# A transformer tower on one Trainium2 core: a product moved on TensorE, layernorm statistics and row sums on ScalarE, a fold moved on VectorE

## The chip, the cores and the metric

The kernel runs on one core of a Trainium2 chip. The metric is device time in microseconds (us), the median of the runs. The core has five engines that run side by side, each through its own program in order, and that wait for one another with semaphores: PE (TensorE, matrix products), DVE (VectorE), ACT (ScalarE), POOL (GpSimd) and SP (SyncE, which here only starts transfers).

## The reference, cut to what matters

```python
h = tok(log_dt, Lambda, x, 1024)          # 64 tiles of 128 rows x 1024, float32
h = h + attn(layernorm(h))
h = h + ffn(layernorm(h), W_org, lora_down, lora_up, lora_keys, Wq)

def layernorm(x):                          # eps 1e-05, over the 1024 columns
    m = mean(x); v = var(x)
    return (x - m) / sqrt(v + eps)

def attn(x):                               # by row
    f = rfft(x); corr = irfft(f * conj(f))
    weights, delay = top_k(corr, 6)
    w = softmax(weights)
    return sum_k w[k] * x[(t + delay[k]) % 1024]

def ffn(x, ...):                           # by tile of 128 rows for the mean
    base = x @ W_org.T
    q = mean_rows(x) @ Wq.T
    coeffs = softmax(q @ keys.T / sqrt(128))          # 8 experts
    h = x @ lora_down                                  # 8 x 64 columns
    return base + sum_e coeffs[e] * h[e] @ lora_up[e]
```

## The kernel before, in words

A first stage computes the 64 tiles `k` and writes them to memory (`k_rows`); the diff leaves it alone. Then `tower` works on the tiles in a software pipeline. Step i (in the code `r, u` with i = 2r + u) works on five tiles at once; the offset in `has(r, u, off)` and `upto(eng, name, r, u, off)` says on which. The function `step` of each engine is the order of its work, written out by hand; a loop runs steps 2 to 59, and the steps before and after it are unrolled. No scheduler changes the order.

- Tile i+3: its rows `kt` are loaded, the first layernorm's mean and variance are taken (`stats`, lines 940 to 948: two BN_STATS of 512 columns, one BN_AGGR, two TENSOR_SCALAR, on DVE), POOL makes scale and bias of them (lines 809 and 811), ACT normalises into `xn` (868). DVE folds the even part (`evn` and `fo`, 1013 to 1020), POOL the odd part (821 to 828). ACT rounds the folded rows to fp16 (`fh`, 903), DVE takes the remainder (1060), and a transposing transfer makes `foT`.
- Tile i+2: PE does the forward transform (1130) into `fe`, ACT squares (861), POOL adds the squares (`pw`, 817), ACT and DVE split them into fp16 halves (`ph`, 873 and 990), a transfer transposes them (`pT`), and PE does the backward transform (1138). ACT copies one half of the result (`osb`, 892), DVE adds and subtracts (`cb`, 1029 and 1030) and ranks the lags (1032 to 1050, this ends in `vals_ready`). POOL computes addresses (841) and starts the five gathers of shifted rows (`gb`, 844). ACT starts the weighted sum (`part_sum`, 925) with the rows `kb`.
- Tile i+1: DVE adds the five gathers (958 four times, 962 once, in `gather_sum`), takes the second layernorm's statistics, ACT normalises (`x2n`, 888), PE transposes (1144) into `tr`, ACT and DVE make fp16 halves of it (`xT`, 917 and 1083). DVE sums `tr` over rows (`xsum`, 1086), multiplies by the key matrix (1090) and sums (`sc`, 1094). PE averages `sc` over the partitions (`mean`, 1188, the score product); its maximum and exponential (`soft`, `ex`) are the softmax over the experts.
- Tile i: PE multiplies by `lora_down` (1106, `hps`), DVE scales by the coefficients (`hs`, 997), ACT and DVE split (`hh`, 878 and 1005), a transfer transposes (`hT`). PE computes the base product in eight chunks (1113), the first four ahead of the backward transform, the others behind it, and adds the `lora_up` product (1121).
- Tile i-1: DVE adds the product to the rows (976), SP stores them.

What ties the engines together around the change: on PE the order of a step is forward, down, base 0 to 3, backward, base 4 to 7, transposes, lora up, score product. On SP it is load of `kt`, store of `out`, transposed `pT`, two copies of `kt` into `k_twice` (the gathers' source), transposed `hT`, transposed `foT`, load of `kb`. The load of `kb` waits for `acc0_done`, which line 925 on ACT gives:

```python
                if has(r, u, 3):
                    if has(r, u, 2):
                        sp.wait_ge(S["acc0_done"], init_need)
                    sp.dma_start(kb[:, :], k_rows[bass.ds(row3, H), :]).then_inc(base_loaded[t3], 16)
```

Of the kernel before, what the change touches and what calls it, by code (L numbers as in the profile page):

```python
# [15 lines left out]
P = 128  # L16
# [3 lines left out]
L = 1024  # L20
# [569 lines left out]
def tower(nc, v):  # L590
# [8 lines left out]
    with ExitStack() as ctx:  # L599
# [3 lines left out]
        def sem(name):  # L603
            return ctx.enter_context(nc.semaphore(name))

        u16 = sb("u16", [P, 2, RC, L], F16)
        kt = sb("kt", [P, 2, L])
# [4 lines left out]
        fo = sb("fo", [P, 2, 4, Q])  # L612
# [22 lines left out]
        st = sb("st", [P, 12])  # L635
        mv = sb("mv", [P, 2])
# [34 lines left out]
        down_loaded = sem("down_loaded")  # L671

# [4 lines left out]
        names = ("stats1 rstd1 norm1 xn_ready fold_even even_folded fold_odd1 fold_odd fold_hi fold_lo fold_turned "  # L677
                 "f_done sq_done p_ready p_hi p_lo p_turned i_done o_copied corr_done vals_ready wexp_done "
                 "wf_ready acc0_done x2_ready stats2 rstd2 norm2 x2n_ready t3_done xT_hi xT_lo xsum_ready down_done sc_ready "
# [25 lines left out]
        def upto(eng, name, r, u, off, per=1):  # L705

            sm = S[name]
            if isinstance(r, int):
                if 2 * r + u + off >= 0:
                    eng.wait_ge(sm, per * (2 * r + u + off + 1))  # L710
            else:
                eng.wait_ge(sm, r * (2 * per) + per * (u + off + 1))
# [13 lines left out]
        def _(sp):  # L726
# [70 lines left out]
        def _(pool):  # L797
            G = nc.gpsimd
            G.memset(mean_of[:, :], 1.0 / H).then_inc(const_ready, 1)
            G.memset(mhalf[:, :], -0.5).then_inc(const_ready, 1)  # L800
            G.iota(rowbase[:, :], [[0, 1]], base=0, channel_multiplier=ROW).then_inc(const_ready, 1)
            pool.wait_ge(const_ready, 3)

            def step(r, u):
                a = (u + 3) % 2
                if has(r, u, 3):

                    upto(pool, "stats1", r, u, 3)
# [9 lines left out]
                if has(r, u, 3):  # L818
# [6 lines left out]
                    upto(pool, "fold_lo", r, u, 1)  # L825
                    lo, hi = odd[:, 1:Q + 1], odd[:, HALF - 1:Q - 1:-1]
                    G.tensor_tensor(fo[:, a, 2], lo, hi, ALU.subtract).then_inc(S["fold_odd"], 1)
                    G.tensor_tensor(fo[:, a, 3], lo, hi, ALU.add).then_inc(S["fold_odd"], 1)
# [20 lines left out]
        def _(act):  # L849
            A = nc.scalar.activation  # L850
            def step(r, u):
                if has(r, u, 0):

                    upto(act, "smax_done", r, u, 0)
                    A(ex8[:, :], mean[:, :], ACT.Exp, scale=SCORE, bias=soft[:, 1:2],
                      accum_out=soft[:, 2:3]).then_inc(S["sexp_done"], 1)
# [5 lines left out]
                if has(r, u, 3):  # L862
# [5 lines left out]
                    A(xn[:, :], kt[:, a], ACT.Identity, scale=n1[:, a, 0:1], bias=n1[:, a, 1:2]).then_inc(S["xn_ready"], 1)  # L868
                if has(r, u, 2):

                    upto(act, "p_turned", r, u, 1, 16)
                    upto(act, "p_ready", r, u, 2)
                    A(ph[:, 0], pw[:, :], ACT.Copy).then_inc(S["p_hi"], 1)
                if has(r, u, 0):
# [3 lines left out]
                    A(hh[:, 0], hs[:, :], ACT.Copy).then_inc(S["h_hi"], 1)  # L878
                if at(r, u, -3):

                    act.wait_ge(down_loaded, 16)
                    A(d16[:, 0], down_st, ACT.Copy, scale=scale[:, 1:2]).then_inc(down_hi, 1)
                if has(r, u, 1):
# [5 lines left out]
                if has(r, u, 2):  # L889
                    upto(act, "corr_done", r, u, 1)  # L890
                    upto(act, "i_done", r, u, 2)
                    A(osb[:, :], fe[:, 1, 0:M], ACT.Copy).then_inc(S["o_copied"], 1)
                if at(r, u, -2):

                    act.wait_ge(half_loaded, 32)
                    A(w16[:, 0, WH:IC], half[:, :, :], ACT.Copy, scale=scale[:, 0:1]).then_inc(w_hi, 1)
                if has(r, u, 3):
                    a = (u + 3) % 2

                    upto(act, "fold_turned", r, u, 2, 16)  # L900
# [318 lines left out]
```

## Time and profile before

| | us |
|---|---|
| median of 3 runs | 2292.51 |
| lowest and highest run | 2289.16, 2299.26 |
| the profiled execution, its own time | 2293.98 |
| its span, first to last instruction | 2292.2 |
| PE busy, share of the span | 1905.3 (83%) |
| DVE | 1836.8 (80%) |
| POOL | 888.5 (39%) |
| ACT | 797.8 (35%) |
| TensorE's granted clock, mean | 0.93 |

Busy times are of instructions that compute. The trace gives for each instruction its start, its duration and, in brackets, the idle time of its engine before it and who ended it. The five gathers are issued by POOL and show on DVE as waits for `gb`. The pipeline of `tower` begins at about 274 us of the span.

### The profile page before, as it was taken

Reading aid. Unit: us, or ns where it says so; the run is one execution under the profiler, and the core shown is the slowest. Engines: PE = TensorE matmul, PEld = TensorE weight load, DVE = VectorE, ACT = ScalarE, POOL = GpSimd, SP = SyncE. Lnnn points to the kernel's source line nnn. Section 1 sums busy time; section 2 is a strip of 40 time slices with the busy share of each in tenths; the row PEclk is TensorE's granted clock in tenths of the full one; section 3 lists DMA queues with packets and bytes.
Section 4 is the critical chain, followed back from the end, with each engine's and each line's share of the span. In section 5 each row is a group of like instructions: output and inputs, shape, how many; then the busy total and the mean of one; then the engine's idle time right before and its main releaser. Section 6 shows DMA issues by size and latency. Waiting matters only on the chain.

```text
span 2292.2 us, 31253 instructions
## 1 busy us (share of the span) xinstructions
PE 1905.3 (83%) x9620; PEld 1054.2 (46%) x9620; DVE 1836.8 (80%) x3523; ACT 797.8 (35%) x1435; POOL 888.5 (39%) x913
## 2 busy tenths in 40 slices
PE   0467426999988989999998999999998999999898
PEld 0455313444444444444444444444444444445444
DVE  8999647888888788888887888887888788888874
ACT  6799623222323222322323232222223232232221
POOL 3000033444444434444444444433444444444431
PEclk9998757999999999999999999999999999999999
DMA  5377765666666666666666666666766666666762
GB/s 205 108 222 224 226 204 163 203 205 214 220 204 212 203 198 201 205 208 217 220 210 206 216 200 203 199 202 211 220 210 206 214 198 199 197 211 212 220 184 83
DMA packets 388359, 461.92 MB, mean 202 GB/s; under 512 B 280560, under 2 KB 280944, under 8 KB 388208
## 3 DMA queue, kind: packets, MB, share of 16 engines
q1 hardware_dynamic: 342256, 293.86, 43.9%
q0 software_dynamic: 46080, 167.79, 20.6%
q8 instruction: 10, 0.16, 0.0%
q14 instruction: 13, 0.11, 0.0%
HBM read 260.25 MB, written 134.22 MB: 172 GB/s over the span
## 4 chain that ended last, share of the span: by engine, by line
DMA 25%; DVE 24%; DVEq 20%; issue 9%; POOLq 3%; POOL 3%; PE 2%; ACT 2%; ACTq 0%; SPq 0%
DMA gb<-k_twice,idx 24%; DVEq L959 8%; DVE part_sum L958 5%; DVEq L1008 5%; DVE ph L990 3%; POOLq L842 3%; POOL gb L844 3%; DVE hs L997 2%; DVE m L1032 2%; DVE st L941 2%; DVE evn L1013 2%; DVEq L1036 2%; DVEq L943 2%; DVE cb L1029 1%; DVE fo L1019 1%
## 5 line engine op out<-in xcount | busy, mean ns | idle before, releaser
L1113 PE MATMUL acc<-w,xT 128*128 128x512 f16 x3072 | 683.6, 379 | 0.0
L958 DVE SCALAR_TENSOR_TENSOR part_sum<-gb,wfac,part_sum 128x1024 f32<-128x1024 f32 x256 | 397.2, 1552 | 128.9 <-DMA gb<-k_twice,idx 128.1
L1113 PEld LDWEIGHTS acc<-w,xT 128*128 128x128 f16 x3072 | 300.1, 98 | 349.8
L844 POOL DMA_INDIRECT gb<-k_twice,idx x320 | 307.9, 962 | 154.2 <-issue 154.2
L1106 PE MATMUL hps<-d,xT 128*128 128x512 f16 x1536 | 345.9, 382 | 0.0
L1121 PE MATMUL acc<-u,hT 128*128 128x512 f16 x1536 | 342.2, 379 | 3.6 <-DMA hT<-hh 3.4
L1130 PE MATMUL fe<-fwd,foT 128*128 128x256 f16 x1536 | 262.0, 349 | 63.9 <-DMA foT<-fh 62.8
L1130 PEld LDWEIGHTS fe<-fwd,foT 128*128 128x128 f16 x1536 | 185.7, 124 | 124.5 <-issue 53.7
L1106 PEld LDWEIGHTS hps<-d,xT 128*128 128x128 f16 x1536 | 152.6, 99 | 172.2 <-issue 4.9
L1121 PEld LDWEIGHTS acc<-u,hT 128*128 128x128 f16 x1536 | 148.6, 98 | 174.8 <-DMA hT<-hh 7.7
L841 POOL TENSOR_TENSOR idx<-lag,rowbase 128x5 uint32<-128x5 uint32 x64 | 78.8, 1231 | 371.5 <-DVEq L1051 371.5
L831 POOL TENSOR_TENSOR n<-c,mhalf 128x1 f32<-128x1 f32 x64 | 35.2, 550 | 432.7 <-DVEq L948 432.7
L888 ACT ACTIVATE x2n<-x,n 128x1024 f32<-128x1024 f32 x64 | 79.4, 1241 | 348.5 <-POOL n L833 348.5
L582 PE MATMUL ps_k<-wav,wp 128*128 128x256 f32 x512 | 133.4, 426 | 74.6 <-DVE wp L566 74.6
L1188 PE MATMUL mean<-sc,mean_of 128*128 128x8 f32 x128 | 25.9, 274 | 161.3 <-DVE sc L1094 161.3
L878 ACT ACTIVATE hh<-hs 128x512 f16<-128x512 f32 x64 | 40.3, 630 | 341.4 <-DVE hs L997 341.4
L582 PEld LDWEIGHTS ps_k<-wav,wp 128*128 128x128 f32 x512 | 109.4, 217 | 98.2 <-ACT kst L522 45.3
L861 ACT ACTIVATE sq<-fe 128x1024 f32<-128x1024 f32 x64 | 65.5, 1024 | 240.0 <-PE fe L1130 240.0
L531 ACT ACTIVATE pr<-wb,s2b 128x64 f32<-128x64 f32 x512 | 123.8, 335 | 14.9 <-DVE s2b L548 14.9
L1138 PE MATMUL fe<-inv,pT 128*128 128x258 f16 x768 | 97.8, 277 | 23.5 <-DMA pT<-ph 23.2
L817 POOL TENSOR_TENSOR pw<-sq 128x512 f32<-128x512 f32 x64 | 86.6, 1354 | 70.2 <-ACT sq L861 69.8
L821 POOL TENSOR_TENSOR odd<-xn 128x511 f32<-128x511 f32 x64 | 111.3, 1739 | 2.5 <-ACT xn L868 1.4
(180 smaller groups left out, 2587.6 us busy)
## 6 DMA issues: line engine op xcount, KB each, us to landing
k_twice<-kt SPq DMA_DIRECT2D x128, 512.0 KB, 3.8
k_rows<-kst SPq DMA_DIRECT2D x64, 512.0 KB, 6.3
kt<-k_rows SPq DMA_DIRECT2D x64, 512.0 KB, 8.3
kb<-k_rows SPq DMA_DIRECT2D x64, 512.0 KB, 6.7
out<-x SPq DMA_DIRECT2D x64, 512.0 KB, 8.1
gb<-k_twice,idx POOLq DMA_INDIRECT x320, 10.0
wa<-in_w_re SPq DMA_DIRECT2D x16, 256.0 KB, 2.8
wb<-in_w_im SPq DMA_DIRECT2D x16, 256.0 KB, 3.0
```

The lines of the kernel that those rows point to most:

```text
L531: last = nc.scalar.activation(pr[:, u, j, k], wb[:, u, j], ACT.Copy, scale=s2b[:, u, j, k:k + 1])
L582: last = nc.tensor.matmul(ps[:, j, q * PART:(q + 1) * PART], wp[:, u, j, 2 * q:2 * q + 2].rearrange("p a c -> p (a c)"), wav[:, u, j], sta ...
L821: G.tensor_tensor(odd[:, 1:HALF], xn[:, 1:HALF], xn[:, L - 1:HALF:-1], ALU.subtract)\
L844: G.indirect_dma_start(gb[:, s], None, twice[u % 2], bass.IndirectOffsetOnAxis(ap=idx[:, s:s + 1], axis=0)).then_inc(gathered[s], 16)
L958: stt(part_sum[:, :], gb[:, s], wf[:, t, s:s + 1], part_sum[:, :], ALU.mult, ALU.add)
L959: dve.drain()
L1008: dve.drain()
L1106: m = mm(hps[:, :], x[:, a, c], d16[:, b, c], start=first, stop=last)
L1113: m = mm(acc[:, o], x[:, a, c], w16[:, b, c, o * 512:(o + 1) * 512], start=c == 0 and (a, b) == (0, 0), stop=False, skip_group_check=True)
L1121: m = mm(acc[:, o], hT[:, a, c], u16[:, b, c, o * 512:(o + 1) * 512], start=False, stop=c == RC - 1 and a == 1, skip_group_check=True)
L1130: m = mm(fe[:, part // 2, (part % 2) * Q:(part % 2 + 1) * Q], foT[:, a, 2 * part + c], fwd[:, b, 2 * part + c], start=c == 0 and (a, b) == ...
L1138: m = mm(fe[:, part, 0:MS], pT[:, a, 2 * part + c], inv[:, b, 2 * part + c], start=c == 0 and (a, b) == (0, 0), stop=c == 1 and a == 1)
```

## The change

- PE: the score product of tile i now stands behind the forward product of step i and ahead of the down product; it stood at the end of step i-1. The base product is cut after chunk 1 (`BACK_AT = 2`), not after chunk 3, for the backward product. The transposes wait for `xT_lo` (2 per tile) and no longer for `xsum_ready`.
- ACT: row sums of `tr` come from the accumulator output of the copy into `xT`, which is cut into eight pieces of 128 columns. The first layernorm's sums come from two passes with accumulator output (a Copy for the row sum, a Square with the negated mean as bias), at the start of the step. The Exp of the coefficients moves behind `xn`; `fh` and `osb` move ahead of `x2n`.
- POOL: makes the negated mean, the variance and the eps of the two sums in three small instructions.
- DVE: loses the first layernorm's `stats` and the sum of `tr`; the even fold moves from behind the second layernorm's statistics to between the fourth and the last gathered sum; the maximum of the scores moves between the second and the third gathered sum; `xT`'s remainder is taken in two halves of 512 columns.
- The `up` matrix gets a buffer of its own, `up_st`, and is loaded and converted a step earlier; `fo` has one buffer, not two.

```diff
@@ SP, at the start of tower
-            step(-1, 0)
-            sp.wait_ge(w_lo, 1)
-            sp.dma_start(half[:, :, :], up.rearrange("(c p) o -> p c o", p=P)).then_inc(half_loaded, 16)
-            steps(sp, step, FIRST + 2)
+            sp.dma_start(up_st[:, :, :], up.rearrange("(c p) o -> p c o", p=P)).then_inc(up_loaded, 16)
+            steps(sp, step, FIRST + 1)
@@ POOL
                 if has(r, u, 3):
+                    upto(pool, "row_sum", r, u, 3)
+                    G.tensor_tensor(c1[:, a, 1:2], rows1[:, 0:1], per[:, 0:1], ALU.mult).then_inc(S["mean1"], 1)
+                    upto(pool, "row_squares", r, u, 3)
+                    G.tensor_tensor(share[:, :], rows1[:, 1:2], per[:, 1:2], ALU.mult)
+                    pool.drain()
+                    G.tensor_tensor(c1[:, a, 0:1], share[:, :], per[:, 2:3], ALU.add).then_inc(S["stats1"], 1)
                     upto(pool, "stats1", r, u, 3)
                     G.tensor_tensor(n1[:, a, 0:1], c1[:, a, 0:1], mhalf[:, :], ALU.pow).then_inc(S["rstd1"], 1)
...
@@ ACT
-                if has(r, u, 0):
-                    upto(act, "smax_done", r, u, 0)
-                    A(ex8[:, :], mean[:, :], ACT.Exp, scale=SCORE, bias=soft[:, 1:2],
-                      accum_out=soft[:, 2:3]).then_inc(S["sexp_done"], 1)
+                if has(r, u, 3):
+                    a = (u + 3) % 2
+                    dma_upto(act, k_loaded, r, u, 3)
+                    A(swept[:, :], kt[:, a], ACT.Copy, accum_out=rows1[:, 0:1]).then_inc(S["row_sum"], 1)
+                    upto(act, "mean1", r, u, 3)
+                    A(swept[:, :], kt[:, a], ACT.Square, bias=c1[:, a, 1:2], accum_out=rows1[:, 1:2])\
+                        .then_inc(S["row_squares"], 1)
...
-                    A(xT[:, t, 0].rearrange("p c h -> p (c h)"), tr[:, :, :].rearrange("p a b -> p (a b)"), ACT.Copy)\
-                        .then_inc(S["xT_hi"], 1)
+                    upto(act, "sc_ready", r, u, 0)
+                    for b in range(2):
+                        for c in range(4 * b, 4 * b + 4):
+                            last = A(xT[:, t, 0, c], tr[:, b, (c % 4) * P:(c % 4 + 1) * P], ACT.Copy,
+                                     accum_out=xsum[:, c:c + 1])
+                        last.then_inc(S["xT_hi"], 1)
@@ DVE
-                if has(r, u, 3):
-                    a = (u + 3) % 2
-                    dma_upto(dve, k_loaded, r, u, 3)
-                    stats(kt[:, a], st, mv, c1[:, a], "stats1")
...
-                    V.tensor_reduce(xsum[:, :], tr[:, :, :].rearrange("p a (c h) -> p (a c) h", h=P), axis=AX, op=ALU.add)\
-                        .then_inc(S["xsum_ready"], 1)
@@ PE
                 if has(r, u, 0):
                     upto(pe, "hs_ready", r, u, -1)
-                    upto(pe, "xT_lo", r, u, 0)
+                    upto(pe, "sc_ready", r, u, 0)
+                    mm(mean[:, :], mean_of[:, :], sc[:, :], start=True, stop=True).then_inc(S["mean_done"], 1)
+                    upto(pe, "xT_lo", r, u, 0, 2)
                     down_product(x).then_inc(S["down_done"], 1)
...
-                if has(r, u, 1):
-                    upto(pe, "smax_done", r, u, 0)
-                    upto(pe, "sexp_done", r, u, 0)
-                    upto(pe, "sc_ready", r, u, 1)
-                    mm(mean[:, :], mean_of[:, :], sc[:, :], start=True, stop=True).then_inc(S["mean_done"], 1)
-            BACK_AT = 4
+            BACK_AT = 2
```

The order on DVE, from the gathered sums to the ranking, in one step of the loop. `part_sum<-gb` and `x<-gb` are the gathered sums, `evn` and `fo` the even fold, `cb` the correlation. Before:

```order
411 L958 SCALAR_TENSOR_TENSOR part_sum<-gb,wfac,part_sum 128x1024 x2
412 L990 TENSOR_TENSOR ph<-pw,ph 128x512
413 L958 SCALAR_TENSOR_TENSOR part_sum<-gb,wfac,part_sum 128x1024
414 L997 SCALAR_TENSOR_TENSOR hs<-hps,soft,ex 128x512
415 L958 SCALAR_TENSOR_TENSOR part_sum<-gb,wfac,part_sum 128x1024
416 L1005 TENSOR_TENSOR hh<-hs,hh 128x512
417 L962 SCALAR_TENSOR_TENSOR x<-gb,wfac,part_sum 128x1024
```

and in the changed kernel:

```order
377 L977 SCALAR_TENSOR_TENSOR part_sum<-gb,wfac,part_sum 128x1024 x2
378 L997 TENSOR_REDUCE soft<-mean 128x1
379 L953 TENSOR_SCALAR soft<-soft 128x1
380 L977 SCALAR_TENSOR_TENSOR part_sum<-gb,wfac,part_sum 128x1024
381 L1004 RECIPROCAL soft<-soft 128x1
382 L1007 TENSOR_TENSOR ph<-pw,ph 128x512
383 L977 SCALAR_TENSOR_TENSOR part_sum<-gb,wfac,part_sum 128x1024
384 L1014 SCALAR_TENSOR_TENSOR hs<-hps,soft,ex 128x512
385 L1020 TENSOR_TENSOR evn<-xn 128x511
386 L1021 COPY evn<-xn 128x2
387 L1026 TENSOR_TENSOR fo<-evn 128x256
388 L1027 TENSOR_TENSOR fo<-evn 128x256
```

The split of the power, `ph`, has moved behind the third gathered sum, three small instructions for the softmax stand among the sums, and the even fold stands ahead of the last sum.

The order on POOL between one tile's gathers and the power sum `pw` of the next step. Before:

```order
76 L844 DMA gb<-k_twice,idx 128x1024 x5
77 L712 REGISTER_ALU
78 L809 TENSOR_TENSOR n<-c,mhalf 128x1
79 L811 TENSOR_TENSOR n<-c,n 128x1
80 L817 TENSOR_TENSOR pw<-sq 128x512
```

and in the changed kernel:

```order
97 L854 DMA gb<-k_twice,idx 128x1024 x5
98 L716 REGISTER_ALU
99 L813 TENSOR_TENSOR c<-rows,per 128x1
100 L815 TENSOR_TENSOR share<-rows,per 128x1
101 L817 TENSOR_TENSOR c<-share,per 128x1
102 L819 TENSOR_TENSOR n<-c,mhalf 128x1
103 L821 TENSOR_TENSOR n<-c,n 128x1
104 L827 TENSOR_TENSOR pw<-sq 128x512
```

Three small instructions have come between the gathers and the power sum, the first of which ACT's Square waits for.

## Rows read from the trace of the kernel before

**Rows 1.** The chain that ended last, shares of the span by engine, then by line

```profile
DMA 25%; DVE 24%; DVEq 20%; issue 9%; POOLq 3%; POOL 3%; PE 2%; ACT 2%; ACTq 0%; SPq 0%
DMA gb<-k_twice,idx 24%; DVEq L959 8%; DVE part_sum L958 5%; DVEq L1008 5%; DVE ph L990 3%; POOLq L842 3%; POOL gb L844 3%; DVE hs L997 2%; DVE m L1032 2%; DVE st L941 2%; DVE evn L1013 2%; DVEq L1036 2%; DVEq L943 2%; DVE cb L1029 1%; DVE fo L1019 1%
```

**Rows 2.** Transfer of `pT` by its line: count, first and last start, landing

```profile
L753 SPq DMA_TRANSPOSE pT<-ph x56: 1247/1262/1363, 528.4 to 2195.2; - x56
...
DMA to landing us min/median/max: 3.0/3.1/3.9
```

**Rows 3.** Timeline of one step: start us, duration us, instruction

```profile
1118.80 0.21 DVE L1050 SCALAR_TENSOR_TENSOR val<-own,m,keep 128x2 f32<-128x2 f32 x1
1121.61 1.05 POOL L844 DMA_INDIRECT gb<-k_twice,idx  x1 [1.20 <-issue]
1122.78 0.67 SPq L779 DMA_DIRECT2D kb<-k_rows  x1
1126.71 0.94 POOL L844 DMA_INDIRECT gb<-k_twice,idx  x1 [0.30 <-issue]
1128.74 1.28 DVE L958 SCALAR_TENSOR_TENSOR part_sum<-gb,wfac,part_sum 128x1024 f32<-128x1024 f32 x1 [0.20 <-DMA gb<-k_twice,idx]
1131.48 1.29 DVE L958 SCALAR_TENSOR_TENSOR part_sum<-gb,wfac,part_sum 128x1024 f32<-128x1024 f32 x1 [1.46 <-DMA gb<-k_twice,idx]
1136.97 1.28 DVE L958 SCALAR_TENSOR_TENSOR part_sum<-gb,wfac,part_sum 128x1024 f32<-128x1024 f32 x1
1144.72 0.43 DVE L1029 TENSOR_TENSOR cb<-fe,osb 128x257 f32<-128x257 f32 x1 [0.67 <-ACT osb L892]
1148.48 0.22 DVE L1050 SCALAR_TENSOR_TENSOR val<-own,m,keep 128x2 f32<-128x2 f32 x1
```

**Rows 4.** The chain that ended last, a gather of the next step

```profile
1153.88 10.74 DMA gb<-k_twice,idx
```

**Rows 5.** Waits of the steps from 528.4 to 2195.2 us: total us, times, longest

```profile
PE mean L1188 <- DVE sc L1094: 131.6, 55, 2.9
```

**Rows 6.** Groups by line, 900 to 1200 us: count, busy us, mean ns, idle

```profile
L917 ACT ACTIVATE xT<-tr 128x1024 f16<-128x1024 f32 x10 | 10.0, 1002 | 0.0
L1086 DVE TENSOR_REDUCE xsum<-tr 128x8 f32<-128x1024 f32 x10 | 12.1, 1214 | 0.0
L941 DVE BATCH_NORM_STATS2 st<-kt 128x6 f32<-128x512 f32 x10 | 6.8, 683 | 0.0
L903 ACT ACTIVATE fh<-fo 128x1024 f16<-128x1024 f32 x10 | 10.4, 1045 | 0.0
L907 ACT ACTIVATE e<-val,nv 128x6 f32<-128x6 f32 x10 | 3.0, 300 | 31.3 <-DVEq L1051 31.3
L907 ACT ACTIVATION_READ_ACCUMULATOR e<-val,nv 128x1 f32 x10 | 1.9, 187 | 0.0
L817 POOL TENSOR_TENSOR pw<-sq 128x512 f32<-128x512 f32 x10 | 12.8, 1282 | 6.5 <-ACT sq L861 6.5
L809 POOL TENSOR_TENSOR n<-c,mhalf 128x1 f32<-128x1 f32 x10 | 5.7, 568 | 7.4 <-DVEq L948 7.4
```

**Rows 7.** One small POOL instruction, 56 times: min, median, max ns

```profile
L811 POOL TENSOR_TENSOR n<-c,n x56: 183/184/1252, 521.6 to 2189.3; 128x1 f32<-128x1 f32 x56
```

**Rows 8.** Transfers from 1119 to 1149 us, 40 slices: busy tenths

```profile
DMA  0004999979999999999999990000059998900000
```

**Rows 9.** PE's timeline of one step at full granted clock

```profile
1229.51 1.49 PE L1138 MATMUL fe<-inv,pT 128*128 128x258 f16 x12
1230.84 5.34 PE L1113 MATMUL acc<-w,xT 128*128 128x512 f16 x24
1236.02 1.04 PE L1144 MATMUL tr<-ident,x2n 128*128 128x128 f32 x8
1236.89 5.34 PE L1121 MATMUL acc<-u,hT 128*128 128x512 f16 x24
...
1276.51 2.79 PE L1130 MATMUL fe<-fwd,foT 128*128 128x256 f16 x24 [0.22 <-DMA foT<-fh]
```

More of the change, by code:

```diff
@@ L634, in tower @@
         soft = sb("soft", [P, 4])
-        st = sb("st", [P, 12])
-        mv = sb("mv", [P, 2])
+        swept = sb("swept", [P, L], F16)
+        rows1 = sb("rows1", [P, 2])
+        share = sb("share", [P, 1])
+        per = sb("per", [P, 3])
         st2 = sb("st2", [P, 12])
@@ L703, in has, with upto @@
             return not isinstance(r, int) or 0 <= 2 * r + u + off < NT
-        def upto(eng, name, r, u, off, per=1):
+        def upto(eng, name, r, u, off, per=1, short=0):
             sm = S[name]
@@ L868, in step @@
                     A(xn[:, :], kt[:, a], ACT.Identity, scale=n1[:, a, 0:1], bias=n1[:, a, 1:2]).then_inc(S["xn_ready"], 1)
+                if has(r, u, 0):
+                    upto(act, "smax_done", r, u, 0)
+                    A(ex8[:, :], mean[:, :], ACT.Exp, scale=SCORE, bias=soft[:, 1:2],
+                      accum_out=soft[:, 2:3]).then_inc(S["sexp_done"], 1)
                 if has(r, u, 2):
@@ L878, in step @@
                     A(hh[:, 0], hs[:, :], ACT.Copy).then_inc(S["h_hi"], 1)
+                if has(r, u, 3):
+                    a = (u + 3) % 2
+                    upto(act, "fold_turned", r, u, 2, 16)
+                    upto(act, "fold_odd", r, u, 3, 2)
+                    upto(act, "even_folded", r, u, 3)
+                    A(fh[:, 0], fo[:, :, :].rearrange("p a b -> p (a b)"), ACT.Copy).then_inc(S["fold_hi"], 1)
+                if has(r, u, 2):
+                    upto(act, "corr_done", r, u, 1)
+                    upto(act, "i_done", r, u, 2)
+                    A(osb[:, :], fe[:, 1, 0:M], ACT.Copy).then_inc(S["o_copied"], 1)
                 if at(r, u, -3):
@@ L882, in step @@
                     A(d16[:, 0], down_st, ACT.Copy, scale=scale[:, 1:2]).then_inc(down_hi, 1)
+                if at(r, u, -2):
+                    act.wait_ge(half_loaded, 32)
+                    A(w16[:, 0, WH:IC], half[:, :, :], ACT.Copy, scale=scale[:, 0:1]).then_inc(w_hi, 1)
+                    act.wait_ge(up_loaded, 16)
+                    A(u16[:, 0], up_st[:, :, :], ACT.Copy, scale=scale[:, 2:3]).then_inc(up_hi, 1)
                 if has(r, u, 1):
@@ L965, in step @@
             def step(r, u):
+                if has(r, u, -1):
+                    upto(dve, "acc_done", r, u, -1)
+                    t = (u - 1) % 2
+                    stt(x2[:, t], acc[:, :, :].rearrange("p a b -> p (a b)"), scale[:, 3:4], x2[:, t],
+                        ALU.mult, ALU.add).then_inc(S["out_ready"], 1)
+                if has(r, u, 1):
+                    upto(dve, "acc0_done", r, u, 1)
+                    gather_sum(r, u, (0, 1))
                 if has(r, u, 0):
```

114 lines of the change are left out of this document (46 added, 68 removed).

## The prediction

> **What bounds the kernel now.** I read the page's chain of waits first [rows 1]. It runs through DVE and its queue (44%), through the gathers `gb` (24%) and hardly through PE (2%), although PE has the largest busy share. So the step is a loop of DVE's ranking, POOL's gathers and DVE's sums. Its length: 56 steps began their `pT` between 528.4 and 2195.2 us [rows 2], which makes 1666.8/55 = 30.3 us a step.
>
> One step in order [rows 3]. Call v the end of the ranking, 1119.0. POOL issues the first gather at v+2.6 and has issued the last at v+8.65. The first arrives at v+9.7 and the second at v+12.5; there DVE stops waiting, for the last time but one. From 1131.48 it works through to 1148.70, the next v, with one pause of 0.67 for `osb`: 17.2 us of work. 12.5 + 17.2 = 29.7. In the next step the third gather is the one waited for, 10.74 us behind its issue at 1153.88 [rows 4], so at v+15.9. The transfers are the reason: they are at 8 or 9 tenths of all engines without a break from slice 8 to slice 23, v+6 to v+18, the five gathers among `kb`, `kt` and `out` [rows 8].
>
> PE waits 131.6/55 = 2.4 us a step for the score product [rows 5]. That wait looks like the prize and is not the bound.
>
> **The change part by part.**
>
> *DVE's removed work: worth nothing by itself.* The statistics of `kt` (two BN_STATS at 0.68 us, some 2.0 us with the aggregate and the drains) and the sum of `tr` (1.21) [rows 6] are 3.2 us a step. Both lie between v and the second gather, where DVE then waits 0.20 + 1.46 us [rows 3]. With both gone it waits longer. Their cover is the gathers' flight; if the gathers come earlier, the 3.2 us are what lets DVE use it.
>
> *DVE's order.* `osb` ahead of `x2n` takes away the 0.67 us. The softmax's maximum (two small ones, 0.33) and the reciprocal (0.15) now stand behind the second gather. The even fold was in the chain and stays in it. From the second gather to the next v: 17.2 - 0.67 + 0.33 + 0.15 = 17.0 us. From the fourth sum on it was 1148.70 - 1136.97 = 11.7; less 0.67 and with `hs` (0.75 and its 0.2 of queue) it is 12.0 us.
>
> *The gathers: earlier.* `kb` was issued at 1122.78, v+3.8, and `kt` behind it. `kb` waits for the weighted sum on ACT, which now stands behind eight pieces, not one, and behind transposes that come later (below). Eight pieces: the trace has no copy of 128 columns with accumulator. The bounds: 8 x 0.30 = 2.4 us, the whole time of the small Exp of 6 columns with its read, and 8 x (0.30 + 0.19) = 3.9 with the read counted behind it; I take 3.0, since the read starts inside the Exp. It was 1.00 [rows 6]. With the transposes' end at about v+1, the pieces end at v+4.1, `part_sum` (1.24) at v+5.4, and `kb` is issued at v+5.5, 1.7 us later. The first gathers run alone so much longer. The transfers' total is the same, so the last gather still lands at about v+17; the second moves from v+12.5 to about v+9.5 and the third from v+15.0 or 15.9 to v+12.5, by estimate from 1.5 us for a gather alone and twice that when shared (eight transfers of 0.5 MB in the 12 us of rows 8). By gathers alone the step would be: third gather 12.5, its sum 1.4, reciprocal and `p` 1.1, then 12.0: 27.0 us.
>
> *The new chain ACT and POOL: the bound I expect.* POOL is in its gathers until v+8.65. Then: negated mean, held by a DVE sum, to 9.1; Square on ACT, to 10.5 (1.04 for 1024 columns as `fh`, 0.09 for a pointer bias, 0.19 for the read); share and eps, 0.2 each with drains, to 11.2; pow 0.57; product 0.2; to 12.2; `pw` 1.28 alone [rows 6] and about 2.2 if a DVE sum runs beside it, to 14.0; Exp and `ph` on ACT, to 14.9. DVE takes the remainder of `p` at v+15.0, not at 13.6 as the gathers would allow. With it 1.1 us, then 12.0: the next v is 28.1 us behind the last. **I forecast 28.1 us a step.**
>
> The small POOL instructions are where this can miss. The same one takes 183 ns or up to 1252 [rows 7], long when DVE runs a sum. The Trainium skill (GPSIMD Engine Reference, Specifications) says that GpSimd shares its SBUF interfaces with VectorE and contends with DVE instructions that have two SBUF inputs. By that rule the removed DVE work, which has one input, is the kind that never held POOL up; the gathered sums stay. The trace agrees, with the 183 and 1252 ns, and so the rule feeds a rival below.
>
> *PE.* At full granted clock a step costs, start to start: forward 2.63, four blocks of 24 at 5.18 (1230.84 to 1236.02), backward 1.33, transposes 0.87, score 0.4: 26.0 us [rows 9]. It must wait for `pT`: 15.0 + 1.1 + 3.1 landing [rows 2] = v+19.2, then backward 1.33, six chunks 7.8, transposes 0.9: v+29.2, 1.1 us behind the next v. That is the v+1 used above, so the pieces fit. PE then idles some 2 us a step ahead of the backward product, no longer ahead of the score product. Cutting base after chunk 1 costs nothing while `pT` is the later one.
>
> *ACT.* It gains 1.15 + 1.3 + 2.0 = 4.5 us of work a step on 9. It waits for others most of the step, so it costs only inside the chain above. The Trainium skill (ScalarE: Activation LUTs, Rules for kernel authors) says to do adds and products on VectorE, not on ScalarE, as VectorE is faster per element. That speaks against the change; here the row is 1.24 us for two BN_STATS starts against about 2.5 for two passes, and the difference is paid by an engine that is idle. By that page's figures (186 ns + 0.833 ns a column, 93 ns of overlap) eight pieces take an estimated 1.6 us and the sum would change by nothing, for POOL's gathers end later.
>
> *SP.* The order is kept. `hT` is issued behind the copies, at v+22, lands at v+27; `lora_up` needs it at v+29. `foT` is issued at v+1.4 and lands at v+5.7; the forward product comes at v+6.5. Nothing.
>
> *Start and end.* The first steps load and convert `up` earlier, by a wait less on SP; at the end two tiles run unpipelined and the eight pieces are 2 us longer each. I take +3 us, between -5 and +8.
>
> **Sum.** 30.3 - 28.1 = 2.2 us a step by 60 steps = 132 us; 2294.0 - 132 + 3 = **2165 us**, against the profiled execution. The median of the runs is 1.5 us lower, well inside the range.
>
> **Rivals.**
>
> *PE is the bound.* If the pieces are cheaper and POOL's small instructions meet no sum (each at 0.18), `p` is ready at v+13.6 and the step is 27.0, or 26.0 if the gathers gain more. For it: PE's 26.0 is near, and a PE without a pause keeps the granted clock, now 0.93. Against: the POOL chain above. At 26.7 us: 2294 - 216 + 3 = 2081.
>
> *The gathers keep their times.* If `kb` and `kt` do not delay, or `pT` and `out` take the freed share, the second gather stays at v+12.5 and the third at v+15.0 to 15.9: 12.5 + 17.0 = 29.5, or 15.9 + 14.5 = 30.4. For it: all the bytes are the same and the engines of the transfers are full [rows 8]. Against: it is the order in which they start that changes. At 30.0: 2294 - 18 + 3 = 2279.
>
> *POOL is held four times: slower.* The place is POOL's four small instructions ahead of `pw`. If each is held by a two-input DVE instruction at 1.25 instead of 0.18 [rows 7], they add 4.3 us, of which 1.0 is in my sum: `p` at v+18.3, the step 31.4 us, 2294 + 66 + 3 = 2363. It decides from `p` at v+17.2 on. For it: the sums fill most of v+8 to v+14. Against: DVE has gaps there, as it waits for gathers.
>
> **How the numbers follow.** My forecast (27.5 to 29.0 us a step, 2129 to 2219) gets 0.55, PE as bound 0.13, unchanged gathers 0.18, the slower one 0.08, and 0.06 is for what I did not see, such as a later `foT` or a half clock behind a pause. The range, 2095 to 2275, takes in the forecast, the nearer half of the first rival and most of the second. About 0.5% is what a measurement of this kernel can tell from no change. Faster by more than that: 0.55 + 0.13 + 0.10 + 0.03 = 0.81; within: 0.08 of the second rival and 0.01 = 0.09; slower: 0.10.
>
> **What would show it.** Right: steps of about 28 us; DVE waiting for `ph` or for gathers ahead of the third sum; PE's pause ahead of the backward product and none ahead of the score product; `kb` issued at v+5 or later; the second gather by v+10. Wrong: gathers at v+12.5 still; small POOL instructions at 1 us each; `pT` no longer waited for; a step above 29.5 or below 27.

## The result, and the profile of the changed kernel

The changed kernel takes 2579.25 us, the median of 4 runs (2575.25 to 2585.70), beside 2293.10 for the kernel before on the same chip (2289.16 to 2299.26): 1.1248 times as long, 95% interval 1.1212 to 1.1284. It is 12.5% slower; the forecast was 2165 us, with a range to 2275.

The page of the changed kernel: busy times, the chain that ended last, and two groups by line.

```profile
PE 1932.1 (75%) x9620; PEld 1058.7 (41%) x9620; DVE 1614.4 (62%) x3200; ACT 1022.3 (40%) x2651; POOL 898.0 (35%) x1108
...
issue 34%; DVEq 15%; POOL 12%; DVE 11%; PE 6%; ACT 5%; POOLq 4%; DMA 2%; ACTq 0%; SPq 0%
...
L1145 PE MATMUL fe<-inv,pT 128*128 128x258 f16 x768 | 174.0, 416 | 464.8 <-DMA pT<-ph 464.8
...
L817 POOL TENSOR_TENSOR c<-share,per 128x1 f32<-128x1 f32 x64 | 12.1, 189 | 510.8 <-issue 510.5
```

DVE is 222 us less busy than before, as intended, and nothing was gained by it. In place of the gathers' 24% [rows 1] the chain has 34% of "issue": an engine stood still and waited for nothing that the profile names. The last line says where. The small instruction that adds eps is busy 12.1 us in all, and POOL idles 510.8 us ahead of it, 8.0 us each time.

The waits of the changed kernel from 600 to 2400 us (us in total, times, longest).

```profile
POOL c L817 <- issue: 423.8, 51, 10.1
PEld fe L1145 <- issue: 392.5, 51, 9.4
ACT xn L880 <- POOL n L821: 388.2, 51, 9.3
PE fe L1145 <- DMA pT<-ph: 368.8, 51, 9.0
DVE soft L1004 <- ACT ex L884: 338.1, 51, 7.0
```

One stall is seen four times: POOL waits 8.3 us a step, ACT waits 7.6 for POOL, DVE 6.6 for ACT, PE 7.2 for `pT`. On PE the wait for the score product, 2.4 us a step [rows 5], is gone and this one has come.

A timeline of one step of the changed kernel (start, duration, instruction, idle time before it).

```profile
1197.14 0.22 DVE L1061 SCALAR_TENSOR_TENSOR val<-own,m,keep 128x2 f32<-128x2 f32 x1
...
1204.63 0.94 POOL L854 DMA_INDIRECT gb<-k_twice,idx  x1 [0.30 <-issue]
1205.58 0.21 POOL L813 TENSOR_TENSOR c<-rows,per 128x1 f32<-128x1 f32 x1
1205.82 1.15 ACT L867 ACTIVATE swept<-kt,c 128x1024 f16<-128x1024 f32 x1 [0.64 <-POOL c L813]
...
1207.14 0.19 POOL L815 TENSOR_TENSOR share<-rows,per 128x1 f32<-128x1 f32 x1 [1.35 <-ACT swept L867]
...
1216.35 0.19 POOL L817 TENSOR_TENSOR c<-share,per 128x1 f32<-128x1 f32 x1 [9.02 <-issue]
...
1217.48 1.27 POOL L827 TENSOR_TENSOR pw<-sq 128x512 f32<-128x512 f32 x1
...
1219.52 1.09 DVE L1007 TENSOR_TENSOR ph<-pw,ph 128x512 f16<-128x512 f32 x1 [0.35 <-ACT ph L890]
...
1223.91 2.74 PE L1145 MATMUL fe<-inv,pT 128*128 128x258 f16 x12 [7.45 <-DMA pT<-ph]
...
1232.68 0.22 DVE L1061 SCALAR_TENSOR_TENSOR val<-own,m,keep 128x2 f32<-128x2 f32 x1
```

With v = 1197.36, the end of the ranking, `share` is done at v+10.0 (the working of the prediction has share and eps, together, at v+11.2). Then POOL stands for 9.02 us. The only thing between the two lines of the program is `pool.drain()`, put there so that the second instruction reads a finished `share`, and the trace has it as an instruction of POOL's queue (count: ns minimum/median/maximum, first and last start).

```profile
L816 POOLq DRAIN  x57: 7787/8795/10222, 502.6 to 2474.3; - x57
```

From there all is late by about 7: `ph` ends at v+23.3 (forecast 16.1), `pT` is there at v+26.5 (19.2), and the next v comes 12.3 us behind the end of `ph` (12.0). The steps are 35.1 us long, where 28.1 were forecast: 58 starts of `pT` from 515.9 to 2517.3 us, 2001.4/57. The sum of the prediction with 35.1 in it, 2294.0 + 4.8 x 60 + 3 = 2585 us, is the profiled execution's own time of 2585.70 us.

The kernel before has a drain on POOL too, behind `idx`, and no gather is in flight there. Its trace has it so.

```profile
L842 POOLq DRAIN  x58: 685/1685/1694, 511.7 to 2238.8; - x58
```

So the theory, called D: a drain on POOL waits until the gathers that POOL itself has issued have landed. The last one was issued at 1204.63, and `c` starts 11.7 us later. The gathers of the changed kernel land like this behind the start of their issue (minimum/median/maximum): first all of them, then the one issued at 1204.63, with the drain behind it.

```profile
DMA to landing us min/median/max: 6.1/8.5/12.4
...
L854 POOL DMA_INDIRECT gb<-k_twice,idx x1: 937/937/937, 1204.6 to 1204.6; - x1
DMA to landing us min/median/max: 11.4/11.4/11.4
...
L816 POOLq DRAIN  x1: 9157/9157/9157, 1207.1 to 1207.1; - x1
```

That gather has landed at 1216.0, and the drain ends at 1216.26. It is so for all 62 drains of the trace that have gathers ahead of them: each ends 0.25 us (0.245 to 0.255) behind the landing of the last gather, though the drains themselves last up to 10.2 us and differ by microseconds.

Two rivals remain to be ruled out. One is that every drain of POOL costs much, whatever is in flight. The other is that it waits for all transfers of the core. Against the second speaks the same trace: at the end of 40 of the 41 drains between 600 and 2050 us the store `out`, which SP has issued, has not landed yet.

### The profile page after: what moved, and what is told of

It is laid out like the page before. It is cut to its first block, busy times and chain, and to the rows that moved or that the text cites. A ratio compares the mean times of both kernels' runs of the same rounds, so it can differ in the third digit from the quotient of the medians.

```text
span 2583.9 us, 32262 instructions
## 1 busy us (share of the span) xinstructions
PE 1932.1 (75%) x9620; PEld 1058.7 (41%) x9620; DVE 1614.4 (62%) x3200; ACT 1022.3 (40%) x2651; POOL 898.0 (35%) x1108
## 4 chain that ended last, share of the span: by engine, by line
issue 34%; DVEq 15%; POOL 12%; DVE 11%; PE 6%; ACT 5%; POOLq 4%; DMA 2%; ACTq 0%; SPq 0%
POOL gb L854 9%; PE acc L1120 4%; DVEq L1035 4%; DVEq L978 3%; DVE ph L1007 3%; POOLq L852 3%; DVEq L1022 2%; ACT xn L880 2%; DVE m L1043 1%; DVE st L960 1%; ACT ph L890 1%; DVEq L1047 1%; POOL n L819 1%; POOLq L816 1%; DVEq L962 1%
## 5 line engine op out<-in xcount | busy, mean ns | idle before, releaser
L1120 PE MATMUL acc<-w,xT 128*128 128x512 f16 x3072 | 735.6, 399 | 0.0
L1145 PE MATMUL fe<-inv,pT 128*128 128x258 f16 x768 | 174.0, 416 | 464.8 <-DMA pT<-ph 464.8
L977 DVE SCALAR_TENSOR_TENSOR part_sum<-gb,wfac,part_sum 128x1024 f32<-128x1024 f32 x256 | 356.6, 1393 | 49.0 <-DMA gb<-k_twice,idx 44.5
L1145 PEld LDWEIGHTS fe<-inv,pT 128*128 128x128 f16 x768 | 104.6, 142 | 534.8 <-issue 494.1
L880 ACT ACTIVATE xn<-kt,n 128x1024 f32<-128x1024 f32 x64 | 79.4, 1241 | 468.7 <-POOL n L821 468.7
L1137 PE MATMUL fe<-fwd,foT 128*128 128x256 f16 x1536 | 184.0, 278 | 56.3 <-DMA foT<-fh 56.2
L935 ACT ACTIVATE xT<-tr 128x128 f16<-128x128 f32 x512 | 133.1, 291 | 177.1 <-PE acc L1120 172.7
L1094 DVE TENSOR_TENSOR xT<-tr,xT 128x512 f16<-128x512 f32 x128 | 88.5, 692 | 171.2 <-ACT xT L935 171.1
L1137 PEld LDWEIGHTS fe<-fwd,foT 128*128 128x128 f16 x1536 | 151.7, 100 | 93.4 <-issue 55.1
L817 POOL TENSOR_TENSOR c<-share,per 128x1 f32<-128x1 f32 x64 | 12.1, 189 | 510.8 <-issue 510.5
L989 DVE SCALAR_TENSOR_TENSOR x<-acc,scale,x 128x1024 f32<-128x1024 f32 x64 | 82.2, 1284 | 124.7 <-PE acc L1128 124.7
```

The lines of the kernel that those rows point to most:

```text
L935: last = A(xT[:, t, 0, c], tr[:, b, (c % 4) * P:(c % 4 + 1) * P], ACT.Copy, accum_out=xsum[:, c:c + 1])
L977: stt(part_sum[:, :], gb[:, s], wf[:, t, s:s + 1], part_sum[:, :], ALU.mult, ALU.add)
L1094: V.tensor_tensor(xT[:, t, 1, 4 * b:4 * b + 4].rearrange("p c h -> p (c h)"), tr[:, b], xT[:, t, 0, 4 * b:4 * b + 4].rearrange("p c h -> p ...
L1120: m = mm(acc[:, o], x[:, a, c], w16[:, b, c, o * 512:(o + 1) * 512], start=c == 0 and (a, b) == (0, 0), stop=False, skip_group_check=True)
L1137: m = mm(fe[:, part // 2, (part % 2) * Q:(part % 2 + 1) * Q], foT[:, a, 2 * part + c], fwd[:, b, 2 * part + c], start=c == 0 and (a, b) == ...
L1145: m = mm(fe[:, part, 0:MS], pT[:, a, 2 * part + c], inv[:, b, 2 * part + c], start=c == 0 and (a, b) == (0, 0), stop=c == 1 and a == 1)
```

## The experiments

Ratios are to the kernel before, run beside each on the same chip; the brackets are 95% intervals.

### The drain replaced by a semaphore

```diff
-                    G.tensor_tensor(share[:, :], rows1[:, 1:2], per[:, 1:2], ALU.mult)
-                    pool.drain()
+                    G.tensor_tensor(share[:, :], rows1[:, 1:2], per[:, 1:2], ALU.mult).then_inc(S["share1"], 1)
+                    upto(pool, "share1", r, u, 3)
```

> The changed kernel with one edit: POOL's drain between the share and the eps is replaced by a semaphore of its own that the share gives and the eps waits for. Theory D (a POOL drain waits until the gathers that POOL has issued have landed, and that hold is the loss): the eps follows the share within 0.3 us, POOL's 8 to 10 us pause in each step is gone, and the step falls from 35.2 us to the 28.1 of the prediction, the kernel to about 2165 us (2100 to 2275). Rival C (the chain Copy, mean, Square, variance through ACT and POOL is too long in itself): the pause only moves, and the kernel stays above 2450 us.

2245.83 us, ratio 0.9786 (0.9767 to 0.9804). This one line turns +12.5% into -2.1%. The steps are 29.6 us, not the 28.1 of the forecast. The timeline of one step, itself 30.0 us long, shows which part of the forecast remains off (v is 1211.08).

```profile
1210.87 0.21 DVE L1061 SCALAR_TENSOR_TENSOR val<-own,m,keep 128x2 f32<-128x2 f32 x1
...
1215.83 0.35 SPq L783 DMA_DIRECT2D kb<-k_rows  x1
...
1220.73 1.28 DVE L977 SCALAR_TENSOR_TENSOR part_sum<-gb,wfac,part_sum 128x1024 f32<-128x1024 f32 x1 [1.99 <-DMA gb<-k_twice,idx]
...
1221.29 0.78 POOL L815 TENSOR_TENSOR share<-rows,per 128x1 f32<-128x1 f32 x1 [1.35 <-ACT swept L867]
1222.14 0.19 POOL L817 TENSOR_TENSOR c<-share,per 128x1 f32<-128x1 f32 x1
...
1222.65 1.28 DVE L977 SCALAR_TENSOR_TENSOR part_sum<-gb,wfac,part_sum 128x1024 f32<-128x1024 f32 x1 [0.63 <-DMA gb<-k_twice,idx]
...
1223.94 1.27 POOL L827 TENSOR_TENSOR pw<-sq 128x512 f32<-128x512 f32 x1
...
1225.61 2.07 DVE L977 SCALAR_TENSOR_TENSOR part_sum<-gb,wfac,part_sum 128x1024 f32<-128x1024 f32 x1 [1.20 <-DMA gb<-k_twice,idx]
...
1227.84 0.98 DVE L1007 TENSOR_TENSOR ph<-pw,ph 128x512 f16<-128x512 f32 x1
```

The chain of ACT and POOL is now as forecast: `pw` ends at v+14.1 (14.0). The gathers are not: DVE waits for them until v+9.6, 11.6 and 14.5, where the forecast had 9.5 for the second and 12.5 for the third. The third sum then takes 2.07 us beside POOL's `odd` and `fo`, not 1.4. So DVE comes to `ph` at v+16.8, not 15.0, and the step is that much too long: 28.1 + 1.8 = 29.9. Over all steps the end of `ph` is at v+17.4 in the median, 1.3 us behind the forecast's 16.1; with the 12.3 us that follow, that gives 29.7, against 29.6 measured.

### A drain put into the kernel before, gathers in flight

```diff
                     G.tensor_tensor(n1[:, a, 1:2], c1[:, a, 1:2], n1[:, a, 0:1], ALU.mult).then_inc(S["norm1"], 1)
+                    pool.drain()
```

> The kernel before with one drain added on POOL, behind the first layernorm's scale and shift and ahead of the power sum, while the gathers fly. Theory D: the drain lasts until the last gather has landed, some 6 to 8 us, the power sum and with it the transposed power come about 6.5 us later; some 3 us of that are hidden ahead of PE's backward product, DVE holds its sums back for the whole of it, so the step grows by 4 to 6.5 us and the kernel goes to 2530 to 2690 us. Rival C, and the rival that a drain costs only its own short time: no change, 2293 within 1%.

2646.03 us, ratio 1.1535 (1.1515 to 1.1554). The drain in its trace:

```profile
L812 POOLq DRAIN  x56: 8022/8589/10208, 512.5 to 2497.4; - x56
```

Nothing else of the change is in this kernel, and it is slower than the change is. The drain alone is enough. It too ends 0.25 us behind the landing of the last gather, all 62 times.

### The same drain where the gathers have landed

```diff
                     G.tensor_tensor(n2[:, 1:2], c2[:, 1:2], n2[:, 0:1], ALU.mult).then_inc(S["norm2"], 1)
+                    pool.drain()
```

> The kernel before with the same added drain at another place: behind the second layernorm's scale and shift, when all five gathers have landed and the next are not issued. Theory D: the drain is short, under 0.5 us, and nothing changes: 2293 within 0.5%. A rival by which any drain on POOL costs microseconds: as much slower as with the other place.

2326.90 us, ratio 1.0138 (1.0121 to 1.0155). The drain:

```profile
L834 POOLq DRAIN  x59: 712/721/731, 507.2 to 2296.0; - x59
```

0.72 us against 8.6: that settles D against the first rival, that a drain costs much anywhere. It also speaks against the second: copies and `hT` of SP were in flight at the start and at the end of every one of these drains. But "under 0.5 us" was missed, and "no change" is missed by 1.4%, and the new drain's own 0.72 us is not where it comes from: the drain behind `idx` has become shorter in turn, 1.27 us in the median, so the first gather is issued about 0.4 us earlier than before. What is late is `foT`, whose transfer is issued shortly ahead of the gathers. Its landing in the kernel before, and then in this one:

```profile
L773 SPq DMA_TRANSPOSE foT<-fh x57: 1317/1844/2080, 513.0 to 2210.8; - x57
...
DMA to landing us min/median/max: 4.3/4.3/5.9
```

```profile
L773 SPq DMA_TRANSPOSE foT<-fh x57: 1317/1849/2052, 514.4 to 2248.8; - x57
...
DMA to landing us min/median/max: 4.3/6.0/6.7
```

PE waits for it 80.3/48 = 1.7 us a step (`PE fe L1131 <- DMA foT<-fh: 80.3, 48, 2.4`), where the kernel before waits 8.2 us in 50 steps, and the steps are 30.9 us, not 30.3. The two go together in every trace that shows them. In the four kernels with an added drain (the changed one too) the drain behind `idx` takes 1.27 us and `foT` lands in 6.0 to 6.2 us in the median. In the kernels without one that drain takes 1.68 to 1.69 us, and `foT` lands in 4.3 wherever the trace has its landing. That gathers which start 0.4 us earlier delay `foT` is read from this; it was not tried by itself.

### The change with its drain, and two loads moved

The loads of `kb` and `kt` are issued behind `pT`, away from the gathers (the diff stands below, with the loads moved in the changed kernel without a drain). If D holds, the drain gets shorter because the gathers land earlier.

```diff
+                if has(r, u, 2):
...
+                    sp.dma_start(kb[:, :], k_rows[bass.ds(row2, H), :]).then_inc(base_loaded[t2], 16)
...
-                if has(r, u, 3):
...
-                    sp.dma_start(kb[:, :], k_rows[bass.ds(row3, H), :]).then_inc(base_loaded[t3], 16)
```

> The changed kernel as it was measured, with its drain, and only the loads of kb and kt moved behind pT. It tells what the drain waits for. If it waits until the gathers have landed (theory D), it gets shorter as they land earlier: from 8.8 us in the median to between 5.8 and 7.5, the step from 35.1 to 32.5 to 34 us, the kernel to 2410 to 2510 us. Rival: the drain has a length of its own (the making of the gathers' descriptors, or a fixed time behind an issue), which the loads do not touch: 8.8 us still, and 2579 us within 1%.

2468.90 us, ratio 1.0755 (1.0737 to 1.0773), inside what D gives. The steps are 33.3 us. The drain and the gathers' landing:

```profile
L815 POOLq DRAIN  x56: 5182/7020/7772, 525.9 to 2362.2; - x56
...
DMA to landing us min/median/max: 6.0/8.0/10.0
```

Its median has gone from 8.8 to 7.0 us with no line on POOL changed, as the longest landing went from 12.4 to 10.0. The drain follows the last gather closely here too: that gather lands 11.0 us behind its issue in the median of the changed kernel and 9.2 here, and the drain ends 0.25 us behind it, all 62 times. A length of the drain's own, which was the rival of this experiment, would not have moved.

### Statistics of the first layernorm back on DVE

```diff
-                    G.tensor_tensor(share[:, :], rows1[:, 1:2], per[:, 1:2], ALU.mult)
-                    pool.drain()
...
-                    A(swept[:, :], kt[:, a], ACT.Copy, accum_out=rows1[:, 0:1]).then_inc(S["row_sum"], 1)
...
+                if has(r, u, 3):
+                    a = (u + 3) % 2
+                    dma_upto(dve, k_loaded, r, u, 3)
+                    stats(kt[:, a], st, mv, c1[:, a], "stats1")
```

POOL's three small instructions, its drain and ACT's two passes over `kt` are out; DVE's statistics stand behind the update of `out`, as before.

> The changed kernel with the first layernorm's statistics back on DVE (behind the update of the output rows, ahead of the first gathered sum), so without the two ACT passes, the three small POOL instructions and the drain. Theory D: the loss is gone here too, the step is 27 to 29 us, the kernel 2080 to 2230 us; the 2.0 us of DVE time lie under the gathers' flight. Rival P (the other parts, the score product behind the forward product or the eight pieces, are what costs): it stays above 2400 us.

2307.00 us, ratio 1.0049 (1.0032 to 1.0065): a miss. All the rest of the change, with neither drain nor passes on ACT, is slightly slower than the kernel before. Against the first experiment (0.9786) the statistics on ACT are worth 2.7%. DVE's waits for gathers (600 to 2100 us), first with statistics on ACT, then on DVE:

```profile
DVE part_sum L977 <- DMA gb<-k_twice,idx: 111.4, 101, 2.9
```

```profile
DVE part_sum L966 <- DMA gb<-k_twice,idx: 11.5, 15, 1.4
```

The cover under which DVE's statistics were free, 2.2 us a step, is used up here. The prediction had said what follows then: if the gathers come earlier, this work is what lets DVE use it.

### The lighter DVE in the kernel before

```diff
-                V.bn_stats(st_[:, 0:6], src[:, 0:512])
-                V.bn_stats(st_[:, 6:12], src[:, 512:1024])
+                V.bn_stats(st_[:, 0:6], src[:, 0:512:k])
+                V.bn_stats(st_[:, 6:12], src[:, 512:1024:k])
...
+                        V.tensor_copy(xsum[:, 0:1], tr[:, 0, 0:1]).then_inc(S["xsum_ready"], 1)
```

In the loop k is 8, and the copy of one column stands in place of the sum of `tr`. The kernel leaves out most of the statistics and of the row sums, so its output is not that of the reference; it serves for its time alone.

> The kernel before, with two pieces of DVE work left out in the loop: the first layernorm's statistics are taken of every eighth column, and the sum of tr over rows is replaced by the copy of one column; some 2.2 us of DVE time a step. My step 'removed DVE work between the ranking and the second gather is worth nothing by itself': 2293 within 1%. The rival, that each microsecond of DVE counts: 2293 less 60 times 2.2 = 2160 us.

2285.46 us, ratio 0.9970 (0.9958 to 0.9982). DVE's waits for gathers, in the kernel before and then here:

```profile
DVE part_sum L958 <- DMA gb<-k_twice,idx: 96.1, 90, 3.1
```

```profile
DVE part_sum L959 <- DMA gb<-k_twice,idx: 189.8, 102, 3.5
```

Work is gone from DVE, 93.7 us more of waiting have come in 1500 us, and the time moves by 0.3%. "Worth nothing by itself" held, and with it that PE's wait for the score product was not the bound: that wait fell from 120.2 to 69.8 us, and PE's wait for `foT` rose from 8.2 to 57.4.

### The base product cut at four again

```diff
-            BACK_AT = 2
+            BACK_AT = 4
```

> The changed kernel with the semaphore, and the base product cut behind chunk 3 again (BACK_AT = 4). PE waits for pT with the cut behind chunk 1, 2.7 us a step in the first experiment; two more chunks (2.6 us) ahead of the backward product fill that wait. So by my step 'the cut costs nothing while pT is the later one' the kernel is the same within 0.7%. A rival by which the early backward product is a part of the gain: slower by 1 to 3%.

Against the kernel without drain, only the cut is undone. 2289.52 us, ratio 0.9988 (0.9977 to 1.0000): 2% slower than with the cut at two, where I expected the same. The waits for gathers go from 111.4 to 257.2 us. Its timeline (v is 1200.70):

```profile
1200.49 0.21 DVE L1061 SCALAR_TENSOR_TENSOR val<-own,m,keep 128x2 f32<-128x2 f32 x1
...
1204.37 0.71 SPq L783 DMA_DIRECT2D kb<-k_rows  x1
...
1210.57 1.28 DVE L977 SCALAR_TENSOR_TENSOR part_sum<-gb,wfac,part_sum 128x1024 f32<-128x1024 f32 x1 [3.13 <-DMA gb<-k_twice,idx]
...
1213.59 1.90 DVE L977 SCALAR_TENSOR_TENSOR part_sum<-gb,wfac,part_sum 128x1024 f32<-128x1024 f32 x1 [1.73 <-DMA gb<-k_twice,idx]
```

PE is done earlier relative to the ranking, so `kb` is issued at v+3.7 and not v+4.75, and the second gather waited for comes at v+12.9, not v+11.6. In the median over all steps `kb` is issued at v+3.8 against v+5.9, and the third gather lands at v+15.4 against v+13.9. This gave the theory called G: what sets the gathers' arrival is which transfers start beside them.

### The two loads moved away from the gathers

```diff
-                if has(r, u, 4):
...
-                    sp.dma_start(kt[:, t4], k_rows[bass.ds(row4, H), :]).then_inc(k_loaded[t4], 16)
...
                                  ph[:, :, :].rearrange("p a f -> p (a f)"), transpose=True).then_inc(S["p_turned"], 16)
+                if has(r, u, 2):
+                    if has(r, u, 1):
+                        sp.wait_ge(S["acc0_done"], init_need)
+                    sp.dma_start(kb[:, :], k_rows[bass.ds(row2, H), :]).then_inc(base_loaded[t2], 16)
+                if has(r, u, 4):
...
+                    sp.dma_start(kt[:, t4], k_rows[bass.ds(row4, H), :]).then_inc(k_loaded[t4], 16)
...
-                    sp.dma_start(kb[:, :], k_rows[bass.ds(row3, H), :]).then_inc(base_loaded[t3], 16)
```

In the kernel without drain:

> The changed kernel with the semaphore (as in the first experiment), and on SP the loads of kb and kt moved from ahead of and behind the step's end to behind the transposed power pT, so that only out shares the transfers with the gathers. Theory G (with the drain gone, the gathers' arrival sets the sums again, because kb and kt share the transfers with them): the third gather comes at about v+12.5 instead of v+14.6, the step falls from 29.6 to 27.5 to 28.5 us, the kernel to 2120 to 2180 us. Rival W (DVE's work and POOL's chain set the step, not the arrival): 2245 within 1%.

2215.26 us, ratio 0.9659 (0.9635 to 0.9683); steps of 29.3 us. The direction is right, the size smaller than expected (2120 to 2180).

The same move in the kernel before:

```diff
+                    sp.dma_start(kb[:, :], k_rows[bass.ds(row2, H), :]).then_inc(base_loaded[t2], 16)
...
-                    sp.dma_start(kb[:, :], k_rows[bass.ds(row3, H), :]).then_inc(base_loaded[t3], 16)
```

> The kernel before with the same two loads moved behind pT and nothing else. Theory G: the second gather comes earlier than v+12.5 here too, until DVE's own work without waits, 26.4 us of a step of 29.7, is reached with the score product's 0.5: a step of 28 to 29 us, 2150 to 2220 us. Rival W: 2293 within 1%.

2241.82 us, ratio 0.9781 (0.9757 to 0.9805). The wait for gathers falls from 96.1 to 21.9 us (`DVE part_sum L957 <- DMA gb<-k_twice,idx: 21.9, 36, 1.5`). Again the direction is right and the size smaller than expected (2150 to 2220); the steps are 29.4 us. One move on SP gives the kernel before as much as the whole change without its drain.

### The cut at four, loads moved

```diff
-            BACK_AT = 2
+            BACK_AT = 4
```

> The changed kernel with the semaphore and the late loads, and the base product cut behind chunk 3. With the loads in their old place this cut made the kernel 2289 us instead of 2246. Theory G says how: PE ends its transposes 2 us earlier against the ranking, part_sum and with it kb start 1 us earlier and take the transfers from the gathers. With kb and kt behind pT that way is closed, so the cut should now cost nothing: 2215 us within 0.7%. Rival (the early backward product itself is the gain): 2255 to 2265 us, the same 2% as before.

2211.72 us, ratio 0.9625 (0.9607 to 0.9642), the fastest of all. With `kb` and `kt` out of the gathers' way the cut at two, worth 2% above, is worth nothing: the intervals, 0.9607 to 0.9642 and 0.9635 to 0.9683, overlap. That speaks for G: the cut acted through the time at which `kb` starts. The granted clock is 0.968 on the mean, the highest of all kernels.

### The row sums back on DVE, loads moved

```diff
-                        for c in range(4 * b, 4 * b + 4):
-                            last = A(xT[:, t, 0, c], tr[:, b, (c % 4) * P:(c % 4 + 1) * P], ACT.Copy,
-                                     accum_out=xsum[:, c:c + 1])
+                        A(xT[:, t, 0, 4 * b:4 * b + 4].rearrange("p c h -> p (c h)"), tr[:, b], ACT.Copy)\
+                            .then_inc(S["xT_hi"], 1)
...
+                    V.tensor_reduce(xsum[:, :], tr[:, :, :].rearrange("p a (c h) -> p (a c) h", h=P), axis=AX, op=ALU.add)\
+                        .then_inc(S["xsum_ready"], 1)
```

> The changed kernel with the semaphore and the late loads, and the row sums of tr back on DVE: xT's first half is two copies of 512 columns on ACT without accumulator, and DVE sums tr (1.2 us). DVE waits 1.6 us a step for xT's pieces and 1.8 for PE's update of the output rows ahead of the gathered sums, so the 1.2 us fit into these waits: 2215 us within 0.7%. The rival, that the row sums on ACT are a part of the gain: slower by 1% or more.

2218.88 us, ratio 0.9653 (0.9636 to 0.9669), the same as with the row sums on ACT (0.9659). With the loads moved, the eight pieces on ACT gain nothing.

## Why the prediction was wrong

**The step that failed** is a term in the chain of ACT and POOL: "share and eps, 0.2 each with drains, to 11.2". From the end of the Square the term was 0.7 us, and in the step shown it took 9.5, to v+19.2: 8.8 us too little, all of it the drain, which took 9.16 us there. The term took a drain for a fraction of a microsecond; the runs show that on POOL it lasts until the last of the engine's own gathers has landed. The Square had ended 0.8 us early, at v+9.7, and `pw` ran alone in 1.27 us, where some 1.8 were counted; 7.2 us reached the end of `ph`, and 7.0 the step. The term was sized by drains of other places, and not by what POOL had in flight when this one starts, though the same paragraph has POOL in its gathers until v+8.65. No rival had it: the slower one, "POOL is held four times", put 4.3 us on the small instructions. The small instructions themselves were not held in the changed kernel's step. In the step shown of the first experiment two of them were, by 0.6 to 0.7 us each (`share` at 0.78 beside a gathered sum). That is the size of the contention there; the Trainium skill (GPSIMD Engine Reference, Specifications) says that GpSimd contends with DVE instructions of two SBUF inputs, and the trace agrees, with 0.78 against 0.19 us.

**The gathers' arrivals** were mis-sized too, which only costs with the drain gone: in the step shown the second came at v+11.6, not v+9.5, and the third at v+14.5, not v+12.5. In the median the third lands at v+15.5 in the kernel before and at v+13.9 without the drain: 1.6 us earlier, where about 3 were forecast. I had taken 1.5 us for a gather alone. The smallest landing in the trace without drain is 4.5 us behind the start of an issue that takes 1.07, so even the quickest gather needed some 3.4 us beyond its issue. With this term and the longer third sum, 28.1 becomes 29.9 against a measured 29.6. In the prediction's own sum, steps of 29.6 us give 2294.0 - 0.7 x 60 + 3 = 2255 us; 2245.83 was measured without the drain. So even without the drain the forecast of 2165 us would have missed by 81 us, and that this time lies inside the range to 2275 owes to the width of the range.

**Cutting base after chunk 1 "costs nothing"** missed in the other direction: with the loads in their old place the cut is worth 2%, as it delays `kb`. The prediction has the delay of `kb` as a gain, through the eight pieces and the later transposes, but did not see that it is the cut which makes the transposes late.

**What held.** DVE's removed work is worth nothing by itself (0.3% for the lighter DVE). PE's pause moved from the score product to ahead of the backward product, and 2.7 us a step of it are left without the drain. From `ph` to the next v, 12.0 forecast, were 12.3, with the drain and without. `pw` came at v+14.1 without the drain (14.0 forecast). The statistics on ACT paid: with the drain gone they are worth 2.7%. The rule that the prediction holds against this speaks, in the Trainium skill (ScalarE: Activation LUTs, Rules for kernel authors), of bf16 in operations of one source, where VectorE is up to about 3 times faster. The rows here are float32, and the measurement decides. The eight pieces of `xT` ran at a pitch of 0.25 us, 2.0 us in all where I had taken 3.0, and below the lower bound of 2.4; three of them:

```profile
1200.84 0.28 ACT L935 ACTIVATE xT<-tr 128x128 f16<-128x128 f32 x1 [3.04 <-PE acc L1120]
...
1201.11 0.27 ACT L935 ACTIVATE xT<-tr 128x128 f16<-128x128 f32 x1
...
1202.61 0.32 ACT L935 ACTIVATE xT<-tr 128x128 f16<-128x128 f32 x1
```

**What stays open.** With the loads moved, the steps are still 29.1 to 29.3 us, and no experiment tells how much of that is the chain of POOL and how much the gathers. Why the statistics on DVE cost 1.1 us a step when the wait that they fill was 2.2 was not tried apart either. And the drain was shown to follow POOL's own gathers, and not the loads, copies and stores that SP issues; that it would follow transfers of another engine with the same buffer was not tried.

## What to carry to other kernels

A drain on POOL behind its own gathers is priced by what these still have to go, not by the instructions ahead of it: order two small instructions there by the first one's semaphore, and keep drains for places where none of POOL's gathers is under way. When a chain ends in gathers, look first at which loads start beside them: moving two loads of 512 KB gave the kernel before 2.2% in one edit, as much as all that the change moved between engines. And before taking work off an engine, see what it waits for next to it: 93.7 us of work and waiting changed places for 0.3%.

## What was not expected of the hardware

- POOL's drain takes 8.6 to 8.8 us in the median with five of its own gathers in flight, 7.0 us when these land earlier, and 0.72 us when they have landed, with transfers of SP under way. With gathers in flight it ends 0.25 us behind the landing of the last one.
- The drain behind `idx` fell from 1.69 to 1.27 us (medians) in every kernel in which another stood earlier in the step; in these kernels `foT` landed in 6.0 to 6.2 us and not 4.3. What in the chip ties these together stays open.
- The backward product behind PE's long pause takes 2.74 us, where it took 1.49 at full granted clock [rows 9]: the granted clock of that stretch was 0.50, the lower of the two levels (1.2 of 2.4 GHz), after a pause of 7.45 us. The mean granted clock of the changed kernel is 0.88, of the one before 0.93, of the fastest 0.968.
- A copy of 128 columns on ACT with accumulator output, its read included, follows the last one every 0.25 us.
